# Softshrink in one operation per bank, inverse H transform in tiles of 64 rows, loops of the engines unrolled

## The chip, the cores and the metric

The kernel runs on one core of a Trainium2 chip. The metric is the device time of one execution in microseconds (us). Before the change it is 2272.13 us, the median of three runs (2271.08 to 2272.34).

## What is computed

A MetaFormer block on x of shape 4 x 64 x 64 x 384 in f32: a Fourier token mixer with a residual, then a feed-forward layer with a residual. Cut to what matters:

```python
xf = jnp.fft.rfft2(ln_c(x), axes=(1, 2), norm='ortho')          # real W transform, then complex H transform
o1r = gelu(xr @ w1[0] - xi @ w1[1] + b1[0]); o1i = gelu(xi @ w1[0] + xr @ w1[1] + b1[1])   # 8 blocks of 48
o2r = o1r @ w2[0] - o1i @ w2[1] + b2[0];     o2i = o1i @ w2[0] + o1r @ w2[1] + b2[1]
o2r, o2i = softshrink(o2r, 0.01), softshrink(o2i, 0.01)         # sign(v) * max(|v| - 0.01, 0)
x = x + jnp.fft.irfft2(o2r + 1j * o2i, s=(64, 64), axes=(1, 2), norm='ortho')   # inverse H, then inverse W
x = x + gelu(ln_t(x) @ w_in.T + b_in) @ w_out.T
```

## The kernel before

**Stages.** The 16384 tokens go in 32 batches of 512. Stage one takes a batch through the first normalisation and the W transform (`wdft`, L1056) and stores its spectrum to DRAM. Stage two takes a group of four frequency columns (`u` = 0 to 3), 32 groups in all, through the H transform (`hdft`), the two block-diagonal layers (`l1`, `l2`), the softshrink and the inverse H transform (`ihdft`, L1118), and stores the result to DRAM. Stage three takes a batch through the inverse W transform (`iw`, L1188), the residual, the second normalisation, a transpose (`xT`, L1193) and the two large products (`mm_up`, L1208, and `mm_down`, L1219).

**Order of the work.** It is written out by hand and is the same on every engine. First, nine batches of stage one run alone. Then come nine steps (`stage2`), each with group s of stage two and one batch of stage one: in the first half of a step TensorE does four rounds of H transform of group s, first layer of group s-1 and one column of the inverse H transform of group s-2; in the second half four rounds of second layer of s-1 and W transform. A short tail prepares the large weights and does the first batch of stage three up to its transposes. Last come 32 slots (`slot`), each with one batch of `mm_up` and `mm_down` in twelve rounds m; the small pieces of the other stages are put between them by the table `SIDE`: for each m, what stands after `mm_up` and what stands after `mm_down`. These pieces use PSUM banks 6 and 7 in turn, and each waits until the piece two places before it is evicted (`emptied`). Slots 0 to 13 have pieces of all stages, slots 14 to 22 no stage one, and slots 23 to 31 stage three alone. Groups 9 to 31 pass through slots 0 to 22, group 8 is finished in slot 0, and groups 0 to 7 belong to the steps and the tail. In groups 0, 8, 16 and 24 one more small product for the Nyquist column goes through every piece (L711, L1121).

**Loops.** `run_steps` and `run_slots` write the first and last steps and slots out; the middle ones are loops of the engines (`Fori`) of two steps or slots per pass: steps 3 to 6, slots 2 to 5, 8 to 13, 16 to 21 and 24 to 29.

**Softshrink and inverse H transform.** The second layer of a quarter q leaves a bank of 128 x 384: the partitions hold two columns of 64 rows each (`du`), and in the free direction lie four channel blocks of 48 real and 48 imaginary values. ScalarE writes relu(v - lam) of the bank to SBUF (`l2_relu`, L930). VectorE then takes min(v + lam, that) in four operations of 64 partitions x 192 (`shrink`, L701): one for each of du and real or imaginary, so that real rows land on partitions 0 to 63 of `z` and imaginary rows on 64 to 127. One matmul of 128 rows against `h_inv` then does a column of the inverse H transform:

```python
mm = pe.matmul(bk[:, 0:C], h_inv_dc if both else h_inv, z[:, u], start=True, stop=not both)   # L1118
```

ScalarE evicts each column (`ihdft_out`, L943). SyncE issues the DMAs: spectrum columns in (`load_cols`, L347), the shuffle between the H transform and the first layer (L355), the inverse spectrum out (L359). GpSimd does the small reciprocal roots of the normalisations, in the steps a part of the split of the first layer's output (L507), and twice a PARTITION_ALL_REDUCE of a maximum (L503, L519).

## Time and profile before

| | |
|---|---|
| median of three runs | 2272.13 us |
| all runs | 2271.08, 2272.13, 2272.34 us |
| span of the profiled execution | 2273.8 us |
| TensorE matmuls, busy | 2110.7 us (93%), 13340 records |
| TensorE weight loads, busy | 1249.7 us (55%) |
| VectorE, busy | 1341.5 us (59%), 2762 instructions |
| ScalarE, busy | 861.5 us (38%) |
| GpSimd, busy | 171.6 us (8%) |
| mean granted TensorE clock | 0.973 of full speed |

The profile holds no time of its own for the profiled execution beside its span; what lies around the span is therefore not known, and the span is 1.7 us above the median of the three runs. Durations of TensorE overlap: a matmul's record lasts longer than the distance to the next one's start, so sums of records say less than distances between starts. An f32 matmul of the program shows as two MATMUL records.

### The profile page before, as it was taken

To read this page: it belongs to the slowest core of one execution; us is meant where nothing else is said; L and a number is where in the kernel's file an instruction comes from. 1 tells how busy PE (TensorE), PEld (TensorE's weight loads), DVE (VectorE), ACT (ScalarE), POOL (GpSimd) and SP (SyncE) were. 2 spreads that over 40 slices of the span, in tenths; PEclk is the share of its full clock that TensorE was granted. 3 is DMA by queue.
4 is the path that set the end of the run, shared out by engine and by line. 5 is a ranking of instruction groups with operands and counts; after the bars stand their busy time and mean duration, and the time that the engine had idled before them with its cause. 6 is when DMAs were issued, how large, how long until landed. Compare 5 with 4: busy or idle time off the path is not lost.

```text
span 2273.8 us, 36318 instructions
## 1 busy us (share of the span) xinstructions
PE 2110.7 (93%) x13340; PEld 1249.7 (55%) x13340; DVE 1341.5 (59%) x2762; ACT 861.5 (38%) x1403; POOL 171.6 (8%) x307
## 2 busy tenths in 40 slices
PE   4567789999999999999999999999999999999999
PEld 2345555555555555555555555555555555555554
DVE  6678766566556656655665565555565554444543
ACT  5446643444444344444434333333333322222221
POOL 2123610000000000000000000000000000000000
PEclk8778889999999999999999999999999999999999
DMA  7756732323334223333323232332222122111100
GB/s 236 205 154 199 207 98 67 95 76 102 108 111 112 71 73 98 98 111 111 100 69 91 60 88 84 84 84 84 56 60 81 57 57 65 45 48 49 42 28 28
DMA packets 162901, 209.89 MB, mean 92 GB/s; under 512 B 20170, under 2 KB 154446, under 8 KB 162772
## 3 DMA queue, kind: packets, MB, share of 16 engines
q1 hardware_dynamic: 157568, 200.98, 31.4%
q10 hardware_dynamic: 5204, 7.11, 1.1%
q8 instruction: 91, 1.49, 0.3%
q14 instruction: 38, 0.31, 0.0%
HBM read 106.60 MB, written 75.50 MB: 80 GB/s over the span
## 4 chain that ended last, share of the span: by engine, by line
PE 68%; DVE 12%; issue 7%; DMA 7%; SPq 3%; ACT 2%; POOL 1%; DVEq 0%; ACTq 0%; POOLq 0%
PE bank L1208 26%; PE bank L1219 25%; PE bank L1062 7%; PE bank L1188 4%; DMA l1in<-gf 4%; DVE z L701 4%; PE bank L1118 3%; SPq L355 3%; PE bank L1193 2%; DVE x L789 2%; DVE region_out L781 1%; DVE stats L757 1%; DMA cols<-spectrum_w 1%; DVE gf L670 1%; DVE region_out L783 1%
## 5 line engine op out<-in xcount | busy, mean ns | idle before, releaser
L1219 PE MATMUL bank<-wout_hi,region_out 128*128 128x384 f16 x3072 | 811.3, 326 | 0.0
L1208 PE MATMUL bank<-region_in,win_hi 128*128 128x512 f16 x2304 | 686.7, 380 | 6.6 <-issue 5.7
L1039 ACT ACTIVATE region_out<-bank,bin_sb,down 128x512 f32<-128x512 f32 x384 | 298.1, 776 | 813.4 <-PE bank L1208 813.4
L1219 PE MATMUL bank<-wout_lo,region_out 128*128 128x384 f16 x1536 | 500.6, 326 | 2.6 <-issue 2.6
L1208 PE MATMUL bank<-region_in,win_lo 128*128 128x512 f16 x1152 | 437.3, 380 | 0.0
L1219 PEld LDWEIGHTS bank<-wout_hi,region_out 128*128 128x128 f16 x3072 | 300.3, 98 | 199.5
L1208 PEld LDWEIGHTS bank<-region_in,win_hi 128*128 128x128 f16 x2304 | 220.4, 98 | 235.7 <-issue 27.7
L783 DVE SCALAR_TENSOR_TENSOR region_out<-region_out,up 128x512 f16<-128x512 f32 x384 | 288.4, 751 | 13.7
L781 DVE TENSOR_SCALAR region_out<-region_out,up 128x512 f16<-128x512 f32 x384 | 184.3, 480 | 186.3 <-ACT region_out L1039 153.0
L701 DVE SCALAR_TENSOR_TENSOR z<-bank,lam,relu 64x192 f32<-64x192 f32 x512 | 212.6, 415 | 34.8 <-ACT relu L930 21.2
L1219 PEld LDWEIGHTS bank<-wout_lo,region_out 128*128 128x128 f16 x1536 | 150.3, 98 | 112.2 <-issue 22.5
L675 DVE SCALAR_TENSOR_TENSOR l2in<-o,sinv,l2in 96x512 f16<-96x512 f32 x128 | 97.7, 764 | 188.3 <-ACT l2in L923 174.8
L670 DVE SCALAR_TENSOR_TENSOR gf<-bank,gf 96x512 f16<-96x512 f32 x128 | 87.5, 684 | 184.1 <-ACT gf L910 184.0
L1208 PEld LDWEIGHTS bank<-region_in,win_lo 128*128 128x128 f16 x1152 | 112.7, 98 | 136.6 <-issue 0.8
L772 DVE TENSOR_TENSOR region_in<-bank,region_in 128x384 f16<-128x384 f32 x128 | 71.0, 557 | 178.4 <-ACT region_in L988 178.4
L1056 PE MATMUL bank<-x1n,mats 128*128 128x384 f32 x256 | 119.6, 576 | 34.7 <-ACT x1n L875 29.4
L1062 PE MATMUL bank<-mats,cols 128*96 128x128 f16 x1584 | 114.9, 225 | 30.3 <-DMA cols<-spectrum_w 24.5
L1062 PEld LDWEIGHTS bank<-mats,cols 128*96 128x96 f16 x1584 | 109.5, 128 | 59.4 <-issue 25.9
L1062 PE MATMUL bank<-l1in,w 97*96 97x256 f16 x768 | 109.5, 280 | 27.4 <-DMA l1in<-gf 27.4
L1062 PE MATMUL bank<-w,l2in 97*128 97x96 f16 x1536 | 95.3, 217 | 42.2 <-DVE l2in L675 21.7
L1062 PEld LDWEIGHTS bank<-w,l2in 97*128 97x128 f16 x1536 | 83.5, 104 | 91.1 <-DVE z L701 46.3
L930 ACT ACTIVATE relu<-bank,lam 128x384 f32<-128x384 f32 x128 | 73.9, 578 | 141.4 <-PE bank L1062 98.3
(92 smaller groups left out, 1743.6 us busy)
## 6 DMA issues: line engine op xcount, KB each, us to landing
x<-x_dram SPq DMA_DIRECT2D x36, 768.0 KB, 5.7
cols<-spectrum_w SPq DMA_DIRECT2D x32, 768.0 KB, 6.8
l1in<-gf SPq DMA_DIRECT2D x128, 192.0 KB, 3.9
inverse_h<-y SPq DMA_DIRECT2D x32, 768.0 KB, 4.0
region_in<-inverse_h SPq DMA_DIRECT2D x128, 192.0 KB, 4.3
out_dram<-x SPq DMA_DIRECT2D x32, 768.0 KB, 5.0
x1t<-x_dram SPq DMA_DIRECT2D x28, 768.0 KB, 6.9
spectrum_w<-y SPq DMA_DIRECT2D x92, 192.0 KB, 3.1
```

The source lines that it names most:

```text
L670: dve.scalar_tensor_tensor(lo, bk[0:PAIR, :], G_SCALE, hi, ALU.mult, ALU.subtract).then_inc(g_evac, 1)
L675: dve.scalar_tensor_tensor(lo, o1[0:PAIR, q % 2].rearrange("p (n f) -> p n f", n=2), sinv[0:PAIR, 0:1], hi, ALU.mult, ALU.subtract).then_i ...
L701: dve.scalar_tensor_tensor(dst.rearrange("p (n c) -> p n c", n=4), ps[f, :, o], lam[f, 0:1], above[f, :, o], ALU.add, ALU.min).then_inc(sh ...
L781: dve.tensor_scalar(h16[i][:, 0], h32[i], up[:, 2:3], None, ALU.mult).then_inc(h_hi, 1)
L783: dve.scalar_tensor_tensor(h16[i][:, 1], h32[i], up[:, 2:3], h16[i][:, 0], ALU.mult, ALU.subtract).then_inc(h_lo, 1)
L930: act.activation(relu[:, q % 2], bk[:, 0:4 * PAIR].rearrange("p (n k) -> p n k", n=4), ACT.Relu, bias=lam[:, 1:2]).then_inc(relu_done, 1)
L1039: act.activation(h32[m % HBUF], bank[m % 2][:, 0:NT], ACT.Gelu, bias=bin_sb[:, m:m + 1], scale=down[:, 0:1]).then_inc(gelu_done, 1)
L1056: pe.matmul(bk[:, 0:C], w_fwd, x1n[:, p, t], start=True, stop=True).then_inc(wdft_done, 1)
L1062: mm = pe.matmul(dst, a[:, sa], b[:, sb], start=i == 0, stop=i == 2)
L1188: pe.matmul(bk[:, 0:C], w_inv, v3[:, t], start=True, stop=True).then_inc(iw_done, 1)
L1208: mm = pe.matmul(bank[m % 2][:, 0:NT], w[:, k, hid], xa[:, s, k], start=(i == 0), stop=(i == last))
L1219: mm = pe.matmul(bank[2 + t][:, 0:C], h16[m % HBUF][:, s, t * P:(t + 1) * P], w[:, m], start=(m == 0 and part == 0), stop=(m == MT - 1 and ...
```

## The change

The softshrink of a bank becomes one operation of 128 partitions x 384; `z` keeps the layout of the bank (partitions are du and row; real and imaginary lie in the free direction). The inverse H transform contracts over row and over real and imaginary, so each column is now two accumulated matmuls of 64 rows, and two columns (du = 0, on partitions 0 to 63, and du = 1, on 64 to 127) are done together, into banks 6 and 7, with `tile_position` telling in which rows of the array each lies. In `SIDE` the four columns become two pairs (`PAIRED`), and the transposes and the last W transform move beside them. ScalarE evicts both columns of a pair one after the other. The loops of all engines are written out. The constant matrices grow from 6 to 9 blocks of 128 x 128 f32. Counts of semaphores follow; these lines are left out below.

```diff
-    ([(IH, 0), (WD, 3)], [(TR, 0)]),
-    ([(IH, 1), (TR, 1)], [(TR, 2)]),
-    ([(IH, 2), (TR, 3)], [(IH, 3)]),
+    ([(WD, 3), (TR, 0)], [(IH, 0), (IH, 1)]),
+    ([(TR, 1)], [(TR, 2)]),
+    ([(TR, 3)], [(IH, 2), (IH, 3)]),
 )
+PAIRED = (IH,)
...
-def run_steps(eng, steps, head, tail, body):
...
-    with eng.Fori(0, (steps - head - tail) // 2) as j:
-        for k in range(2):
-            body(j * 2 + (head + k), head + k)
...
+def run_steps(steps, body):
+    for s in range(steps):
         body(s, s)
...
+def run_slots(body):
+    for s in range(NBATCH):
         body(s, s)
...
             def shrink(g, q, bk):
...
-                for du in range(2):
-                    f = slice(du * H, (du + 1) * H)
-                    for r in range(2):
-                        o = slice(r * BS, (r + 1) * BS)
-                        dst = z[r * H:(r + 1) * H, 2 * m + du, hb * 4 * BS:(hb + 1) * 4 * BS]
-                        dve.scalar_tensor_tensor(dst.rearrange("p (n c) -> p n c", n=4), ps[f, :, o], lam[f, 0:1],
-                                                 above[f, :, o], ALU.add, ALU.min).then_inc(shrunk, 1)
+                dve.scalar_tensor_tensor(z[:, m, hb * 4 * PAIR:(hb + 1) * 4 * PAIR], bk[:, 0:4 * PAIR], lam[:, 0:1],
+                                         relu[:, q % 2].rearrange("p n k -> p (n k)"), ALU.add, ALU.min).then_inc(shrunk, 1)
...
             def ihdft_out(g, u, bk):
...
-                act.wait_ge(ihdft_done, g * UG + u + 1)
+                act.wait_ge(ihdft_done, g * UG + u // 2 * 2 + 2)
...
-                    if like >= 2:
-                        ihdft_out(s - 2, q, bank[6 + q % 2])
+                    if like >= 2 and q % 2 == 1:
+                        for u in (q - 1, q):
+                            ihdft_out(s - 2, u, bank[6 + u % 2])
...
-            def ihdft(g, u, bk):
-
-                if u == 0:
-                    pe.wait_ge(shrunk, (g + 1) * 16)
-                both = u == 0 and nyq(g)
-                mm = pe.matmul(bk[:, 0:C], h_inv_dc if both else h_inv, z[:, u], start=True, stop=not both)
...
+            def ihdft(g, m, banks):
+
+                pe.wait_ge(shrunk, g * 4 + 2 * m + 2)
+                if g >= 1 or m >= 1:
+                    pe.wait_ge(v_evac, g * UG + 2 * m)
+                z4 = z[:, m].rearrange("p (n r c) -> p r n c", n=NB, r=2)
+                both = m == 0 and nyq(g)
+                for r in range(2):
+                    for du in range(2):
+                        rows = slice(du * H, (du + 1) * H)
+                        mat = h_inv_dc if both and du == 0 else h_inv
+                        last = r == 1 and not (both and du == 0)
+                        mm = pe.matmul(banks[du][:, 0:C].rearrange("p (n c) -> p n c", n=NB), mat[rows, r], z4[rows, r],
+                                       start=r == 0, stop=last, tile_position=(du * H, 0))
+                        if last:
+                            mm.then_inc(ihdft_done, 1)
                 if both:
...
+                    for r in range(2):
+                        mm = pe.matmul(banks[0][:, 0:C].rearrange("p (n c) -> p n c", n=NB), h_inv_nyq[0:H, r], nyq4[:, r],
+                                       start=False, stop=r == 1, tile_position=(0, 0))
+                    mm.then_inc(ihdft_done, 1)
...
-                    if like >= 2:
-                        freed(v_evac, s - 2, q)
-                        ihdft(s - 2, q, bank[6 + q % 2])
+                    if like >= 2 and q % 2 == 1:
+                        ihdft(s - 2, q // 2, bank[6:8])
...
-                        if i >= 2:
-                            emptied(n, *work[i - 2][2:])
...
+                        paired = kind in PAIRED
+                        if paired and part % 2 == 1:
+                            continue
+                        for k in range(i, i + 1 + paired):
+                            if k >= 2:
+                                emptied(n, *work[k - 2][2:])
...
-N_MATS, N_MATS16 = 6, 3
+N_MATS, N_MATS16 = 9, 3
```

Three places show how the instructions move. The first is TensorE in the first half of step 2, which is a step of a Nyquist group, before the change: `mats,cols` is the H transform of group 2, `l1in,w_16` the first layer of group 1, `z,mats` a column of the inverse H transform of group 0 and `nyq_z,mats` its Nyquist term.

```order
L1062 MATMUL bank<-mats,cols 96x2x64 x12
L1062 MATMUL bank<-l1in,w_16 96x256 x6
L1118 MATMUL bank<-z,mats 128x384
L1121 MATMUL bank<-nyq_z,mats 128x384
L1062 MATMUL bank<-mats,cols 96x2x64 x12
L1062 MATMUL bank<-l1in,w_16 96x256 x6
L1118 MATMUL bank<-z,mats 128x384
L1062 MATMUL bank<-mats,cols 96x2x64 x12
L1062 MATMUL bank<-l1in,w_16 96x256 x6
L1118 MATMUL bank<-z,mats 128x384
```

The same place on TensorE in the changed kernel:

```order
L1034 MATMUL bank<-mats,cols 96x2x64 x12
L1034 MATMUL bank<-l1in,w_16 96x256 x6
L1034 MATMUL bank<-mats,cols 96x2x64 x12
L1034 MATMUL bank<-l1in,w_16 96x256 x6
L1097 MATMUL bank<-z,mats 128x384 x4
L1105 MATMUL bank<-nyq_z,mats 128x384 x2
L1034 MATMUL bank<-mats,cols 96x2x64 x12
L1034 MATMUL bank<-l1in,w_16 96x256 x6
L1034 MATMUL bank<-mats,cols 96x2x64 x12
L1034 MATMUL bank<-l1in,w_16 96x256 x6
L1097 MATMUL bank<-z,mats 128x384 x4
```

A pair of columns is now four matmuls of 64 rows in a row, after the second and after the fourth round; the third round's H transform stands behind one pair, as it stood behind two single columns.

The second place is ScalarE at the end of a slot with all stages (rounds 9 to 11), before the change. `region_out` is the gelu after `mm_up`, `y<-bank,z_down` the eviction of an inverse H column, `region_in` the first eviction of a transpose, `y<-bank` that of the W transform.

```order
L1039 ACTIVATE region_out<-bank,bin_sb,down 128x512
L943 ACTIVATE y<-bank,z_down 128x384
L882 ACTIVATE y<-bank 128x384
L988 ACTIVATE region_in<-bank 128x3x128
L1039 ACTIVATE region_out<-bank,bin_sb,down 128x512
L943 ACTIVATE y<-bank,z_down 128x384
L988 ACTIVATE region_in<-bank 128x3x128 x2
L1039 ACTIVATE region_out<-bank,bin_sb,down 128x512
L943 ACTIVATE y<-bank,z_down 128x384
L988 ACTIVATE region_in<-bank 128x3x128
L943 ACTIVATE y<-bank,z_down 128x384
```

The same place on ScalarE in the changed kernel:

```order
L1011 ACTIVATE region_out<-bank,bin_sb,down 128x512
L853 ACTIVATE y<-bank 128x384
L960 ACTIVATE region_in<-bank 128x3x128
L914 ACTIVATE y<-bank,z_down 128x384 x2
L1011 ACTIVATE region_out<-bank,bin_sb,down 128x512
L960 ACTIVATE region_in<-bank 128x3x128 x2
L1011 ACTIVATE region_out<-bank,bin_sb,down 128x512
L960 ACTIVATE region_in<-bank 128x3x128
L914 ACTIVATE y<-bank,z_down 128x384 x2
```

The evictions of the inverse H columns come in pairs, and the first transpose of the slot comes ahead of the first pair.

The third place is VectorE in the second half of step 1, before the change: `z` is the softshrink, `y` the low part of the W transform, `quarter_max` a maximum over a quarter of a large weight.

```order
L701 SCALAR_TENSOR_TENSOR z<-bank,lam,relu 64x192 x4
L610 TENSOR_TENSOR y<-bank,y 128x384
L634 TENSOR_REDUCE quarter_max<-region_in 128x1
L701 SCALAR_TENSOR_TENSOR z<-bank,lam,relu 64x192 x4
L610 TENSOR_TENSOR y<-bank,y 128x384
```

And in the changed kernel:

```order
L678 SCALAR_TENSOR_TENSOR z<-bank,lam,relu 128x384
L594 TENSOR_TENSOR y<-bank,y 128x384
L618 TENSOR_REDUCE quarter_max<-region_in 128x1
L678 SCALAR_TENSOR_TENSOR z<-bank,lam,relu 128x384
L594 TENSOR_TENSOR y<-bank,y 128x384
```

One operation stands where four stood; the order around it is as it was.

## Rows read from the trace of the kernel before

**Rows 1.** Windows by stage: us, busy by engine (instructions), granted clock, DMA share, GB/s.

```profile
0.00:77.50 77.50, 32.50 (x73) 16.79 (x74) 48.20 (x136) 40.26 (x77) 16.83 (x50) 0.81 0.76 229
77.50:311.40 233.90, 170.28 (x1395) 125.03 (x1396) 175.40 (x375) 132.22 (x232) 85.20 (x108) 0.81 0.64 174
311.40:1244.00 932.60, 899.88 (x5760) 530.80 (x5761) 570.57 (x1182) 382.66 (x624) 45.69 (x98) 1.00 0.34 94
```

**Rows 2.** Waits in slots 0 to 13: us in total, times, longest.

```profile
PE bank L1062 <- DMA l1in<-gf: 16.3, 15, 1.4
...
PE bank L1062 <- DVE z L701: 12.1, 14, 0.9
```

**Rows 3.** TensorE groups by line and shape: busy, mean ns | idle before, releasers.

```profile
L1208 PE MATMUL bank<-region_in,win_hi 128*128 128x512 f16 x2304 | 686.7, 380 | 6.6 <-issue 5.7 <-DVE region_in L772 0.9
...
L1219 PE MATMUL bank<-wout_lo,region_out 128*128 128x384 f16 x1536 | 500.6, 326 | 2.6 <-issue 2.6
...
L1118 PE MATMUL bank<-z,mats 128*128 128x384 f32 x256 | 107.2, 503 | 5.5 <-DVE z L701 3.1 <-DVE nyq_z L711 2.0 <-ACT y L943 0.2
```

**Rows 4.** Timeline of TensorE where the loop of slots 2 to 5 turns.

```profile
580.11 0.60 PE L1208 MATMUL bank<-region_in,win_hi 128*128 128x512 f16 x2 [2.05 <-issue]
```

**Rows 5.** VectorE groups by line and shape, columns as in rows 3.

```profile
L701 DVE SCALAR_TENSOR_TENSOR z<-bank,lam,relu 64x192 f32<-64x192 f32 x512 | 212.6, 415 | 34.8 <-ACT relu L930 21.2
...
L789 DVE SCALAR_TENSOR_TENSOR x<-bank,down,x 128x384 f32<-128x384 f32 x128 | 70.0, 609 | 2.3 <-PE bank L1219 2.3
```

**Rows 6.** Timeline of step 1, second half: start, us, engine, line, operation.

```profile
108.66 1.03 SPq L347 DMA_DIRECT2D cols<-spectrum_w  x1
...
108.83 1.75 DVE L701 SCALAR_TENSOR_TENSOR z<-bank,lam,relu 64x192 f32<-64x192 f32 x4
...
121.17 0.56 DVE L610 TENSOR_TENSOR y<-bank,y 128x384 f16<-128x384 f32 x1
...
122.29 0.56 PE L1062 MATMUL bank<-mats,cols 128*96 128x128 f16 x3
```

**Rows 7.** DMA issues on the page: count, KB each, us to landing.

```profile
cols<-spectrum_w SPq DMA_DIRECT2D x32, 768.0 KB, 6.8
```

**Rows 8.** Timeline of GpSimd behind its two PARTITION_ALL_REDUCEs.

```profile
41.84 0.19 POOL L483 TENSOR_TENSOR vpe<-mv,row 128x4 f32<-128x4 f32 x1 [8.34 <-issue]
...
151.10 0.39 POOL L519 PARTITION_ALL_REDUCE gmax<-amax  x1 [13.12 <-DVE amax L640]
158.90 2.03 POOL L507 TENSOR_TENSOR l2in<-o,sinv 96x512 f16<-96x512 f32 x2 [7.42 <-issue]
```

**Rows 9.** Timeline of step 4, and the start of step 5.

```profile
180.26 0.58 ACT L943 ACTIVATE y<-bank,z_down 128x384 f32<-128x384 f32 x1
...
181.56 0.69 DVE L670 SCALAR_TENSOR_TENSOR gf<-bank,gf 96x512 f16<-96x512 f32 x1 [0.63 <-ACT gf L910]
...
182.16 1.93 DVE L556 BATCH_NORM_STATS2 stats<-x1t 128x6 f32<-128x384 f32 x4
...
184.66 0.68 DVE L670 SCALAR_TENSOR_TENSOR gf<-bank,gf 96x512 f16<-96x512 f32 x1
...
196.00 0.87 PE L1062 MATMUL bank<-mats,cols 128*96 128x128 f16 x12 [1.15 <-DMA cols<-spectrum_w]
```

**Rows 10.** Timeline of the tail ahead of slot 0.

```profile
300.44 3.53 DVE L701 SCALAR_TENSOR_TENSOR z<-bank,lam,relu 64x192 f32<-64x192 f32 x8
...
301.97 0.20 POOL L497 TENSOR_TENSOR rstd<-vpe,row 128x4 f32<-128x4 f32 x1
...
304.00 1.65 DVE L766 TENSOR_SCALAR region_out<-x,mv,rstd 128x384 f32<-128x384 f32 x4
...
305.68 3.56 DVE L701 SCALAR_TENSOR_TENSOR z<-bank,lam,relu 64x192 f32<-64x192 f32 x8
```

**Rows 11.** The chain that ended last: start, us, what.

```profile
218.62 0.65 PE bank L1118 x2
...
403.26 1.95 PE bank L1219 x12
```

More of the change, by code:

```diff
@@ L127, in side_at @@
             if (mm, hh) == (m, half)]
-def run_steps(eng, steps, head, tail, body):
-    for s in range(head):
+def run_steps(steps, body):
+    for s in range(steps):
         body(s, s)
-    assert (steps - head - tail) % 2 == 0
-    with eng.Fori(0, (steps - head - tail) // 2) as j:
-        for k in range(2):
-            body(j * 2 + (head + k), head + k)
-    for s in range(steps - tail, steps):
-        body(s, s)
-def run_slots(eng, body):
-    for first in range(0, NBATCH, PER_IMG):
-        head, tail = (2 if first == 0 else 0), 2
-        for s in range(first, first + head):
-            body(s, s)
-        with eng.Fori(0, (PER_IMG - head - tail) // 2) as j:
-            for k in range(2):
-                body(j * 2 + (first + head + k), first + head + k)
-        for s in range(first + PER_IMG - tail, first + PER_IMG):
-            body(s, s)
+def run_slots(body):
+    for s in range(NBATCH):
+        body(s, s)
 def metaformer(nc, x, w1, b1, w2, b2, w_in, b_in, w_out, dft, dft16, signs, ones, out):
@@ L184, in metaformer @@
         mats = sb("mats", [P, N_MATS, P])
-        w_fwd, h_inv, w_inv, ident, h_inv_dc, h_inv_nyq = (mats[:, i, :] for i in range(N_MATS))
+        w_fwd, w_inv, ident = (mats[:, i, :] for i in range(3))
+        h_inv, h_inv_dc, h_inv_nyq = (mats[:, 3 + 2 * i:5 + 2 * i, :] for i in range(3))
         mats16 = sb("mats16", [P, N_MATS16, 2, P], F16)
@@ L464, in slot @@
                     store_group(g)
-            run_slots(sp, slot)
+            run_slots(slot)
             last = NBATCH - 1
@@ L541, in slot @@
                     rsqrt3(n + 1)
-            run_slots(pool, slot)
+            run_slots(slot)
         @block.vector
@@ L860, in slot @@
                     side(m, 1)
-            run_slots(dve, slot)
+            run_slots(slot)
             final(NBATCH - 1, (NBATCH - 1) % 2)
@@ L1047, in slot @@
                     side(m, 1)
-            run_slots(act, slot)
+            run_slots(slot)
         @block.tensor
@@ L1221, in mm_down @@
                     mm.then_inc(down_done, 1)
-            run_steps(pe, LEAD2, FIRST2, LAST2, stage2)
-            for u in range(UG):
-                freed(v_evac, LAST_G - 1, u)
-                ihdft(LAST_G - 1, u, bank[6 + u % 2])
+            run_steps(LEAD2, stage2)
+            for m in range(2):
+                ihdft(LAST_G - 1, m, bank[6:8])
             pe.wait_ge(win_in, 2 * DMA)
             pe.wait_ge(y_evac, (PRE1 + LEAD2) * TPB)
-            pe.wait_ge(shrunk, LAST_G * 16)
+            pe.wait_ge(shrunk, LAST_G * 4)
             for i in range(W_STEPS):
@@ L1288, in side @@
                     for kind, part, b, i in side_at(like, m, half):
-                        if i >= 2:
-                            emptied(n, *work[i - 2][2:])
-                        elif like == 0:
-                            pe.wait_ge(v_evac, LAST_G * UG + UG - 1 + i)
-                        else:
-                            emptied(n - 1, *before[i - 2][2:])
+                        paired = kind in PAIRED
[4 more added lines that the diff above has]
+                                emptied(n, *work[k - 2][2:])
+                            elif like == 0:
+                                pe.wait_ge(v_evac, LAST_G * UG + UG - 1 + k)
+                            else:
+                                emptied(n - 1, *before[k - 2][2:])
+                        both = (bank[b], bank[2 * SIDE_BANK + 1 - b])
                         if kind == WD:
@@ L1303, in side @@
                         if kind == IH:
-                            ihdft(n + LEAD2, part, bank[b])
+                            ihdft(n + LEAD2, part // 2, both)
                         if kind == NHD:
@@ L1319, in slot @@
                         pe.wait_ge(x1_done, TPB)
-                        for u in range(UG):
-                            freed(v_evac, LAST_G, u)
-                            ihdft(LAST_G, u, bank[6 + u % 2])
+                        for j in range(2):
+                            ihdft(LAST_G, j, bank[6:8])
                     side(m, 0)
@@ L1359, in dft_matrices @@
     two = np.eye(2)
-    mats = [np.kron(two, fwd) * Y_SCALE, h_inv, np.kron(two, inv), np.eye(P),
-            np.concatenate([re_part, hole], 1), np.concatenate([hole, re_part], 1)]
+    mats = [np.kron(two, fwd) * Y_SCALE, np.kron(two, inv), np.eye(P)]
+    for full_inv in (h_inv, np.concatenate([re_part, hole], 1), np.concatenate([hole, re_part], 1)):
+        mats += [np.tile(full_inv[r * H:(r + 1) * H], (2, 1)) for r in range(2)]
     forward = np.stack([h_fwd, np.concatenate([real, none]), np.concatenate([none, real])], 1) * DFT_SCALE
```

56 lines of the change are left out of this document (23 added, 33 removed).

## The prediction

> **What bounds the kernel now.** I read the windows by stage first [rows 1]. In slots 0 to 13 (311 to 1244 us) TensorE's matmuls are busy 899.88 of 932.60 us, at a granted clock of 1.00, which is the level of 2.4 GHz; VectorE is busy 570.57 us there. So a slot is as long as TensorE's work and its few gaps. In the nine steps and the tail (77 to 311 us) no engine is full: TensorE 170 and VectorE 175 of 234 us, at a mean clock of 0.81, which lies between the two levels. There a time is read from the chain of events in a step. The second view, the waits of slots 0 to 13 [rows 2], names the gaps that repeat: 14 waits of at most 0.9 us for the softshrink (12.1 us) and 15 for the shuffled input of the first layer (16.3 us). The third, TensorE's groups [rows 3], adds gaps without a releaser: 5.7 us ahead of L1208 and 2.6 us ahead of L1219. The timeline puts one of 2.05 us at 580.11 [rows 4], between slots 3 and 4, where the first loop over slots turns; the others stand at the two turns of the loop of slots 16 to 21. All differences below are taken from the profiled execution, whose span of 2273.8 us is 1.7 us above the median of the runs; I apply their sum to the median, 2272.1 us.
>
> **The softshrink.** Four operations of 415 ns become one [rows 5]. The nearest row for the new one is L789, the same operation on 128 x 384 with one operand in PSUM: 609 ns alone, 70.0 / 128 = 547 ns in a row. Eight old ones take 3.53 us [rows 10], so a bank takes 1.77 us and the change saves about 1.2 us of VectorE per bank. That is worth nothing by itself, only where somebody waits for it:
> - In the slots, the last quarter of the second layer waits some 0.9 us for a bank that the softshrink of the quarter before frees. 1.2 us less covers all of it: 12.1 us [rows 2], with 0.3 us to spare; next late there would be ScalarE's relu. The two waits of 1.0 us for the Nyquist softshrink [rows 3] go too, as the pair now stands half a round later. Together **-14.1**.
> - Step 1: VectorE works without a gap from 108.83 to 121.73 us, and the H transform of step 2 starts at 122.29, behind its last operation [rows 6]. Its input, issued at 108.66, lands after about 6.8 us [rows 7], at 115.5, so it doesn't take over. Four banks: -4.8.
> - Step 2 ends in a maximum for GpSimd. Behind its PARTITION_ALL_REDUCE GpSimd does nothing for 7.42 us, though its next inputs are there; the other one shows the same 8.34 us in a stretch without loops [rows 8], so it is no matter of the loop that begins there, and stays. It starts as soon as VectorE has the maximum, 4.8 us earlier once more: -4.8.
> - Steps 3 to 8 gain nothing: the H transform of each starts when its columns land (196.00 [rows 9]), and that DMA is issued behind the H transform's evictions, not behind the softshrink.
> - Tail: normalisation starts at 304.00 behind two banks of softshrink; the root that it needs is there at 302.17, so it gains 1.8. Two more banks stand behind it, 2.4 [rows 10]. Taken: -4.0. Stage two in all **-13.6**.
>
> **Loops.** The gaps at turns are 5.7 + 2.6 us [rows 3]. Written-out slots show none of them, and other turns show none. **-8.3**. Other engines gain nothing that TensorE would wait for.
>
> **The inverse H transform.** An f32 matmul of 128 x 384 shows as two records and takes 0.65 us [rows 11], 0.32 a record, where an f16 one takes 1.95 / 12 = 0.162. Two columns take 1.29 us. A pair is now four f32 matmuls of the same 384 columns, eight records, as half the rows don't shorten a stream. No row shows two tiles at work, so the price has bounds: 4 x 0.32 if the two tiles run side by side throughout, 8 x 0.32 = 2.58 if they don't. I take a value between them. The records of one tile stand two by two (tile 0, 0, 1, 1, 0, 0, 1, 1), and starts of matmuls in the trace rise in program order; a record can then overlap only with its neighbour of the other tile. Laid out in units of 0.32 us the starts are 0, 1, 1, 2, 2, 3, 3, 4, and the end is 5 units: 1.61 us, 0.32 more than now. To this comes whatever it costs to go from 128 rows to 64 and back. The shape changes in the trace (f32 to f16, 97 rows to 128) cost no gap, which is the lower bound. The upper bound is that the array runs empty: a matmul of 384 columns lasts 326 ns by its record [rows 3] against a distance of 162, so 0.164 each way, 0.33 a pair. I take 0.08, near the rows that show no gap. So a pair costs 0.40 more.
> - Slots: 24 groups x 2 pairs x 0.40 = 19.2; three Nyquist groups have one f32 matmul more, on one tile, 0.65 each: 2.0. **+21.2**. The transposes that moved now stand ahead of a pair that wants their banks. Their eviction (ScalarE's gelu and copy, then VectorE's subtraction) I cost at nothing, because `mm_down`, 1.95 us [rows 11], stands between; that cover is thin, some 0.2 us, and if it fails it costs a few tenths of a us a slot.
> - Steps 2 to 7: ScalarE now evicts two columns (0.58 each [rows 9]) ahead of the third H transform eviction, and that eviction (181.56 on VectorE) gates VectorE's statistics (182.16) and the last eviction (184.66 [rows 9]), behind which the DMAs go. 6 x (0.58 + 0.40) = 5.9. In the tail and in slot 0 the second pair waits until both columns of the first are evicted, 1.15 each: 2.3. **+8.2**.
> - Constants: 196 KB more at 229 GB/s [rows 1], ahead of the first matmul: **+0.9**, if nothing hides it.
>
> Sum: -14.1 - 13.6 - 8.3 + 21.2 + 8.2 + 0.9 = -5.7 us, so **2266.4 us**. What can be told from no change is about 0.2%, 4.5 us; the forecast lies just beyond it. With 0 and 0.33 for the change of rows the sum is -10 and +8.
>
> A rule speaks against the change. The Trainium skill, TensorEngine Tiling (Array Packing), section Key Properties, says that a change of the tiling mode drains the engine; no run here shows one. By that rule the upper bound of 0.33 us a pair would hold.
>
> **Rivals.**
> 1. *The tiles don't overlap*, so the change doesn't do what it says on TensorE. A pair takes 2.58 us, 1.29 more: 48 x 1.29 = 61.9 in the slots, 3.5 + 6 x 1.29 + 2.3 = 13.5 in the steps. -36.0 + 61.9 + 2.0 + 13.5 + 0.9 = +42.3: **2314.4 us**. For it: no row has two matmuls at once, and in the slots TensorE has no slack to take it up. Against it: the pairs write different banks from different partitions, so nothing in the program orders them. It turns the sign: the change breaks even at 0.51 us a pair.
> 2. *The array runs empty at each change of rows*, 0.65 us a pair in all: 31.2 + 2.0 in the slots, 9.7 in the steps. -36.0 + 43.8 = +7.8: **2279.9 us**. For it: TensorE's f32 pieces sit alone between f16 products, two changes a pair. Against it: no present change of shape costs a gap.
> 3. *Full overlap*: 0 more a pair. -36.0 + 2.0 + 5.8 + 0.9 = -27.3: **2244.8 us**. It would need the two tiles' records to start out of program order, or in another order than the program's.
>
> The drain of rival 2 is what the Trainium skill's rule (TensorEngine Tiling, Key Properties) would make of the time.
>
> **How the numbers follow.** The forecast has 0.50 (2256 to 2278: from the lower bound of the row change, less 6 us of error in the steps, to just below rival 2): 0.30 faster, 0.17 within 0.2%, 0.03 slower. Rival 1 has 0.25, all slower. Rival 2 has 0.12: 0.03 within, 0.09 slower. Rival 3 has 0.13, faster. Sums: faster 0.43, same 0.20, slower 0.37. Both signs hold much of the chance, so the range reaches to rival 1 and leaves out part of rivals 1 and 3: 2248 to 2316; the likeliest case's own range is 2256 to 2278.
>
> **What would show it.** Right: distances of 0.32 us between the records of one tile and none between a record and its neighbour on the other, pairs of 1.6 to 1.7 us from the first start to the next f16 start; no wait for the softshrink in slots 0 to 13; VectorE 140 us less busy; no unexplained gap at 580; slots 14 and 22 longer than before, by 0.8 us; step 2 starting 4.8 us earlier. Wrong: pairs of 2.6 us (rival 1), gaps on both sides of a pair (rival 2), or a new wait of TensorE for a transpose's bank ahead of a pair.

## The result, and the profile after

The changed kernel takes 2255.2 us (median of 4, 2253.7 to 2256.5) against 2271.6 us for the kernel before beside it: a ratio of 0.9924, 95% interval 0.9909 to 0.9940, or 16 us less. Timed once more beside the experiments (c0 below) the ratio was 0.9895 (0.9873 to 0.9916). The forecast of 2266.4 us had the sign, and 2255.2 lies inside its range of 2248 to 2316, just below the 2256 to 2278 of its likeliest case; the gain is some three times the forecast one, four times by the second comparison.

The windows by stage, as in [rows 1] (first column transform to slot 0, then slots 0 to 13), and slots 0 to 22 as a whole, after:

```profile
0.00:76.43 76.43, 30.85 (x72) 16.07 (x73) 48.30 (x136) 40.49 (x77) 16.86 (x50) 0.81 0.77 235
76.43:306.19 229.76, 175.51 (x1460) 128.61 (x1461) 138.68 (x265) 127.92 (x232) 84.45 (x108) 0.81 0.63 177
306.19:1226.31 920.12, 900.37 (x5885) 529.23 (x5885) 506.84 (x1010) 380.76 (x624) 47.36 (x98) 1.00 0.35 95
...
306.19:1793.62 1487.43, 1457.13 (x9620) 857.19 (x9620) 796.93 (x1554) 588.57 (x953) 59.98 (x125) 1.00 0.32 87
```

Slot 0 starts 5 us earlier, and slots 0 to 13 last 920.1 instead of 932.6 us, though TensorE is as busy as before: its gaps went, and its work grew. Slots 0 to 22, the ones with side work of stage two, lasted 1502.07 us before, as the window row of the section on softshrink shows. Slots 23 to 30 are unchanged at 50.6 us each. The waits of slots 0 to 13, for [rows 2]:

```profile
PE bank L1034 <- DMA l1in<-gf: 17.4, 14, 1.8
```

It is the one wait of a TensorE matmul left there that amounts to anything; the one for z is gone. The 16.3 us beside it in [rows 2] take in slot 14 as well; slots 0 to 13 alone had 15.0 us in 14 waits, so this wait grew by 2.4 us. TensorE's groups for [rows 3], then VectorE's softshrink for [rows 5] (512 operations, 212.6 us):

```profile
L1192 PE MATMUL bank<-region_in,win_hi 128*128 128x512 f16 x2304 | 685.8, 379 | 0.6 <-DVE region_in L743 0.6
L1203 PE MATMUL bank<-wout_lo,region_out 128*128 128x384 f16 x1536 | 500.5, 326 | 0.0
...
L1097 PE MATMUL bank<-z,mats 64*128 64x384 f32 x512 | 101.2, 514 | 6.3 <-ACT y L914 6.3
```

```profile
L678 DVE SCALAR_TENSOR_TENSOR z<-bank,lam,relu 128x384 f32<-128x384 f32 x128 | 78.5, 615 | 52.7 <-ACT relu L901 50.1
```

The gaps of 5.7 and 2.6 us at loop turns are gone, and the idle time ahead of the inverse H transform has another releaser, ScalarE's eviction. A pair of the inverse H transform between f16 products, on the timeline:

```profile
557.86 0.33 PE L1203 MATMUL bank<-wout_hi,region_out 128*128 128x384 f16 x1
558.11 1.56 PE L1097 MATMUL bank<-z,mats 64*128 64x384 f32 x8
559.61 0.60 PE L1192 MATMUL bank<-region_in,win_hi 128*128 128x512 f16 x2
```

Eight records fit into 1.56 us. In all, 1.75 us pass from the last f16 start ahead (557.86) to the next one behind (559.61).

The steps, answering to [rows 6], step 1's last wait and the start of step 2:

```profile
115.31 0.70 PE L1034 MATMUL bank<-w,nyq_l2in 97*64 97x96 f16 x12 [1.42 <-DVE z L678]
115.94 1.29 PE L1034 MATMUL bank<-mats,cols 128*96 128x128 f16 x11
```

Answering to [rows 9], step 5:

```profile
192.51 1.56 PE L1097 MATMUL bank<-z,mats 64*128 64x384 f32 x8
...
194.21 1.05 ACT L914 ACTIVATE y<-bank,z_down 128x384 f32<-128x384 f32 x2 [0.91 <-PE bank L1097]
195.15 0.58 ACT L881 ACTIVATE gf<-bank 96x512 f16<-96x512 f32 x1
...
195.77 0.69 DVE L654 SCALAR_TENSOR_TENSOR gf<-bank,gf 96x512 f16<-96x512 f32 x1 [1.83 <-ACT gf L881]
```

And the tail, answering to [rows 10]:

```profile
274.41 1.05 ACT L914 ACTIVATE y<-bank,z_down 128x384 f32<-128x384 f32 x2 [4.73 <-DMA inverse_h<-y]
...
275.61 2.93 PE L1097 MATMUL bank<-z,mats 64*128 64x384 f32 x8 [4.96 <-ACT y L914]
```

The reader is to see two things here. ScalarE's two evictions stand ahead of the third column transform's and VectorE waits 1.83 us for that, as forecast. And a pair in the tail, behind an eviction that waited for a store, took 2.93 us, nearly twice as long as in the slots: behind the wait of 4.96 us the granted clock was 0.50 from 275.61 to 278.54 us, the lower of the two levels, 1.2 GHz; the tail's mean was 0.79, the slots' 1.00.

### The profile page after: what moved, and what is told of

It reads as the page before. It is cut to its first block, busy times and chain, and to the rows that moved or that the text cites. A ratio compares the mean times of both kernels' runs of the same rounds, so it can differ in the third digit from the quotient of the medians.

```text
span 2254.3 us, 33785 instructions
## 1 busy us (share of the span) xinstructions
PE 2119.1 (94%) x13604; PEld 1249.3 (55%) x13604; DVE 1200.2 (53%) x2370; ACT 855.0 (38%) x1403; POOL 172.5 (8%) x307
## 4 chain that ended last, share of the span: by engine, by line
PE 79%; DMA 8%; DVE 5%; SPq 4%; issue 2%; ACT 2%; POOL 0%; ACTq 0%; DVEq 0%
PE bank L1192 30%; PE bank L1203 28%; PE bank L1034 9%; PE bank L1172 4%; PE bank L1097 4%; SPq L339 4%; DMA l1in<-gf 4%; PE bank L1028 2%; DMA cols<-spectrum_w 2%; PE bank L1177 2%; DVE x L760 1%; DVE gf L654 1%; DVE stats L540 1%; DMA region_in<-w_in_dram 1%; DMA spectrum_w<-y 1%
## 5 line engine op out<-in xcount | busy, mean ns | idle before, releaser
L754 DVE SCALAR_TENSOR_TENSOR region_out<-region_out,up 128x512 f16<-128x512 f32 x384 | 288.5, 751 | 13.6
L914 ACT ACTIVATE y<-bank,z_down 128x384 f32<-128x384 f32 x128 | 67.1, 575 | 148.1 <-PE bank L1097 131.0
L881 ACT ACTIVATE gf<-bank 96x512 f16<-96x512 f32 x128 | 75.5, 590 | 113.9 <-PE bank L1034 111.5
L594 DVE TENSOR_TENSOR y<-bank,y 128x384 f16<-128x384 f32 x128 | 68.4, 551 | 93.6 <-ACT y L853 93.6
```

What stands on the lines that cost most here:

```text
L754: dve.scalar_tensor_tensor(h16[i][:, 1], h32[i], up[:, 2:3], h16[i][:, 0], ALU.mult, ALU.subtract).then_inc(h_lo, 1)
```

## The experiments

Times are medians, ratios are against the kernel before run beside each, with 95% intervals; 0.2% is 4.5 us. The outputs of e2, e5 and e10 are not the reference's; these three price a part of the change and are no versions to use.

### What the two gains are worth alone

**e1: loops only.** In the kernel before, `run_steps` and `run_slots` become plain Python loops over all steps and slots:

```diff
...
-    with eng.Fori(0, (steps - head - tail) // 2) as j:
-        for k in range(2):
-            body(j * 2 + (head + k), head + k)
+    for s in range(steps):
+        body(s, s)
```

> The kernel before with the engines' loops over the steps and slots written out, and nothing else. Theory (the turn of a loop costs PE some 0.6 us, shown as idle time ahead of the first weights of wout_lo and of the filter's matmuls behind each turn): 8 to 9 us less than before, near 2263. Rival (the gaps lie in time that the slot would wait anyway, or the instructions that now stand in line have to be fetched and cost as much): within 1 us of before.

Measured: 2266.0 us, 0.9964 (0.9948 to 0.9981). The theory holds: slots 0 to 22 are 7.5 us shorter than before, where the gaps had been.

**e2: softshrink only.**

```diff
...
-                        dve.scalar_tensor_tensor(dst.rearrange("p (n c) -> p n c", n=4), ps[f, :, o], lam[f, 0:1],
-                                                 above[f, :, o], ALU.add, ALU.min).then_inc(shrunk, 1)
+                dve.scalar_tensor_tensor(z[:, 2 * m:2 * m + 2].rearrange("p u c -> p (u c)")[:, hb * 4 * PAIR:(hb + 1) * 4 * PAIR],
+                                         bk[:, 0:4 * PAIR], lam[:, 0:1], relu[:, q % 2].rearrange("p n k -> p (n k)"),
+                                         ALU.add, ALU.min).then_inc(shrunk, 1)
```

> The kernel before, loops kept and inverse H on 128 rows, with softshrink as one operation of 128 x 384 per bank. The inverse H matmul reads z in an order that is not the reference's, so the output's values are not its; the instructions and their shapes are those of before but for softshrink. Theory (VectorE's four operations per bank set the z wait in the slots and stretch the steps): 14 us less in the slots (12 of the z wait, 2 of the Nyquist wait) and 8 to 13 us less in stage two, so near 2247. Rival (VectorE sets neither, the waits come from ScalarE or from a transfer): within 3 us of before.

Measured: 2237.0 us, 0.9849 (0.9831 to 0.9867), some 35 us less, 10 more than the theory. The windows from the first column transform to slot 0 and of slots 0 to 22, of the kernel before and of e2:

```profile
77.46:311.37 233.91, 170.29 (x1395) 125.04 (x1396) 175.37 (x375) 132.22 (x232) 85.20 (x108) 0.81 0.64 174
311.37:1813.44 1502.07, 1452.33 (x9422) 860.54 (x9423) 900.91 (x1836) 590.56 (x953) 58.33 (x125) 1.00 0.31 87
```

```profile
75.08:296.16 221.08, 158.47 (x1395) 117.65 (x1396) 138.30 (x268) 130.25 (x232) 84.78 (x108) 0.88 0.65 184
296.16:1772.20 1476.04, 1443.49 (x9422) 862.09 (x9423) 801.31 (x1560) 590.59 (x954) 58.15 (x125) 1.00 0.31 88
```

The slots gave 26.0 us, not 14. A part of the difference is how the wait was read. TensorE ahead of the second layer, in one slot of the kernel before, and in the changed kernel:

```profile
485.86 0.81 PE L1056 MATMUL bank<-x1n,mats 128*128 128x384 f32 x2
486.77 0.68 PE L1062 MATMUL bank<-w,l2in 97*128 97x96 f16 x12
...
491.70 0.81 PE L1056 MATMUL bank<-x1n,mats 128*128 128x384 f32 x2
493.38 0.69 PE L1062 MATMUL bank<-w,l2in 97*128 97x96 f16 x12 [0.87 <-DVE z L701]
```

```profile
484.42 0.81 PE L1028 MATMUL bank<-x1n,mats 128*128 128x384 f32 x2
485.06 0.68 PE L1034 MATMUL bank<-w,l2in 97*128 97x96 f16 x12
```

Free of waits, the second layer starts 0.64 us behind the first start of the f32 pair (484.42 to 485.06). Before, it started 1.68 us behind it in one place, 1.04 us late, of which the column of idle time shows 0.87; and 0.91 us behind it in the other, 0.27 us late, of which it shows nothing. The f32 records are 486 ns long but follow each other at 322: the end that a wait is counted from lies 0.16 us beyond the point at which the next matmul could have started. Both places of slots 1 to 13 together, 26 distances, come to 17.0 us more than 0.322 us each; the wait view of slots 0 to 13 has 12.1. Another 4.5 us went in slot 0 (68.9 to 64.4 us, at a granted clock of 0.96 and 1.00, so in part by the clock). The Trainium skill, Perfetto Trace Analysis, section Tensor Engine Instruction (MATMUL, LD_WEIGHTS), says of such ends that "the TE profile time is a model, not a measurement"; the 486 ns of a record against the 322 ns to the next start agree.

Not all of the 26.0 us are softshrink's. e2 keeps the loops, yet the two gaps ahead of wout_lo in the loop of slots 16 to 21 (2.6 us in [rows 3], 3.0 by distances) aren't in its trace:

```profile
L1213 PE MATMUL bank<-wout_lo,region_out 128*128 128x384 f16 x1536 | 501.4, 326 | 0.0
```

Why they went is not shown. Between e1 and e10 below, both without loops, softshrink gives 24.3 us in slots 0 to 22 (1494.61 to 1470.31).

**e10: both,** the two edits above in one kernel.

> The kernel before with softshrink as one operation of 128 x 384 per bank and the loops written out, the inverse H transform over 128 rows and image by image as before; the inverse H matmul reads z in an order that is not the reference's, so the output's values are not its. Theory (softshrink and loops add up, -36 and -7): 43 us less than before, near 2232; what the row tiles and the pairs cost is then 26 us against the change as a whole, of which the run with full rows gave back 14 to 17, and 8 belong to the images going in pairs. Rival (the two overlap, as the full-rows run of 2239 says): 35 us less, near 2240, and the pairs cost nothing.

Measured: 2234.5 us, 0.9811 (0.9794 to 0.9829), 41 us less than the kernel before in the medians. They add up to within 2 us: in slots 0 to 22 31.8 us, against 26.0 and 7.5 apart, which count those two gaps twice. Windows as above, of e10:

```profile
74.39:303.16 228.77, 166.14 (x1395) 123.88 (x1395) 137.81 (x268) 130.89 (x231) 84.80 (x108) 0.84 0.62 179
303.16:1773.47 1470.31, 1441.37 (x9425) 862.16 (x9424) 800.75 (x1560) 593.00 (x954) 60.05 (x125) 1.00 0.32 88
```

So the changed kernel gave back 17.1 us in slots 0 to 22 (1487.43 against 1470.31) through the inverse H transform and the order around it; e5 parts the two.

### What the row tiles cost

**e5: full rows.** The pairs stay; each is two matmuls over 128 rows instead of four over 64:

```diff
-                for r in range(2):
-                    for du in range(2):
...
-                        mm = pe.matmul(banks[du][:, 0:C].rearrange("p (n c) -> p n c", n=NB), mat[rows, r], z4[rows, r],
-                                       start=r == 0, stop=last, tile_position=(du * H, 0))
+                for du in range(2):
+                    mat = h_inv_dc if both and du == 0 else h_inv
+                    mm = pe.matmul(banks[du][:, 0:C].rearrange("p (n c) -> p n c", n=NB), mat[:, du], z4[:, du],
+                                   start=True, stop=not (both and du == 0))
...
```

> The changed kernel with each pair of the inverse H transform as two matmuls over all 128 rows, as many columns as before and the same reading of z, in place of four over 64 rows; the values that come out mix the real and the imaginary parts of other channels and are not the reference's; the Nyquist term stays on 64 rows. Theory (a pair costs 0.30 us more than in the kernel before because TensorE goes from 128 rows to row tiles and back): 48 pairs at 0.296, 14 us less than the changed kernel, near 2241. Rival (the 0.30 us belongs to the reading of z in steps, or the wait ahead takes it up): within 2 us of 2255.

Measured: 2238.8 us, 0.9847 (0.9829 to 0.9864), 11 to 17 us less than the changed kernel by its two comparisons, around the theory's 14. Timeline of a pair in e5, and slots 1 to 22 of the changed kernel, of e5 and of e10:

```profile
566.29 0.33 PE L1200 MATMUL bank<-wout_hi,region_out 128*128 128x384 f16 x1
566.46 1.45 PE L1094 MATMUL bank<-z,mats 128*128 128x384 f32 x4
567.75 0.59 PE L1189 MATMUL bank<-region_in,win_hi 128*128 128x512 f16 x2
```

```profile
374.37:1793.62 1419.25, 1392.43 (x9210) 819.87 (x9208) 762.11 (x1484) 560.50 (x906) 56.34 (x118) 1.00 0.32 88
```

```profile
374.11:1778.97 1404.86, 1379.33 (x9033) 825.08 (x9032) 762.24 (x1484) 561.00 (x906) 56.38 (x118) 1.00 0.33 89
```

```profile
368.22:1773.47 1405.25, 1378.10 (x9030) 824.96 (x9029) 765.23 (x1489) 563.46 (x906) 56.40 (x118) 1.00 0.33 89
```

From f16 start to f16 start 1.46 us (566.29 to 567.75), against 1.75 with row tiles: 0.08 ahead of the first record and 0.21 to 0.22 from it to the next product. That is some 0.30 us a pair, 13.0 us for the 44 pairs of slots 1 to 22; the windows differ by 14.4, and most of the rest is a longer wait for l1in. e5 reads z in the same steps, so the rival that priced the reading is out; and it takes as long there as e10, where the columns go one by one, so the pairs as such cost nothing in these slots. The weight loads show where the 0.30 us lies, in the changed kernel and in e5:

```profile
558.11 0.95 PEld L1097 LDWEIGHTS bank<-z,mats 64*128 64x128 f32 x8 [0.32 <-issue]
559.60 0.11 PEld L1192 LDWEIGHTS bank<-region_in,win_hi 128*128 128x128 f16 x2 [0.55 <-issue]
```

```profile
566.29 1.00 PEld L1094 LDWEIGHTS bank<-z,mats 128*128 128x128 f32 x4
567.42 0.10 PEld L1189 LDWEIGHTS bank<-region_in,win_hi 128*128 128x128 f16 x1
```

In e5 the pair's first weights are loaded 0.16 us ahead of its first matmul, beside the product before, and the next product's 0.32 us ahead. With row tiles neither load starts more than 0.005 us ahead of its matmul, in all 46 pairs.

**e4: pairs twice.** The four matmuls are issued twice in a row (`for again in range(2):` around the loops, the second counting).

> The changed kernel with the four matmuls of each pair of the inverse H transform issued twice in a row; the output is that of once. Theory (0.30 us is paid once per change between 128 rows and row tiles): 8 more steps of 0.161 us each, 1.29 us a pair, 48 pairs: 62 us more, near 2317. Rival 1 (0.30 us is paid by every run of eight records, whatever stands ahead of it): 1.59 us a pair, 76 more, near 2331. Rival 2 (the pair is hidden in waits): under 50 more.

```profile
644.94 0.33 PE L1204 MATMUL bank<-wout_hi,region_out 128*128 128x384 f16 x1
645.19 2.85 PE L1098 MATMUL bank<-z,mats 64*128 64x384 f32 x16
647.98 0.61 PE L1193 MATMUL bank<-region_in,win_hi 128*128 128x512 f16 x2
```

Measured: 2326.6 us, 74 more than c0. The expectation counted the 48 pairs of slots 0 to 22 only; 16 more stand ahead of them. So the total can't be held against it, but the distance can: from f16 to f16 3.04 us against 1.75, 1.29 us for eight more records, that is four steps of 0.322 with two tiles in each. Slots 1 to 22 give 1.294 us a pair against c0. The 0.30 us is paid once for going to row tiles and back, not by the records; rival 1 of this experiment (1.59 a pair) is out.

**e3: the other order.** `for du` stands outside `for r`, so that one tile's matmuls are issued ahead of the other's.

> The changed kernel with the two matmuls of the first row tile issued ahead of the two of the second, where they took turns. Theory (the two tiles have queues of their own, so their records start 6 to 7 ns apart in any order of issue): no change, 2255. Rival 1 (the records start in the order of the program, and only neighbours of the other tile overlap): of some 15 intervals 7 double, 0.65 us a pair more, 48 pairs, near 2286. Rival 2 (the tiles overlap only while they alternate, else each runs by itself): 1.29 us a pair more, 2317.

```profile
565.35 0.33 PE L1203 MATMUL bank<-wout_hi,region_out 128*128 128x384 f16 x1
565.61 1.57 PE L1097 MATMUL bank<-z,mats 64*128 64x384 f32 x8
567.11 0.61 PE L1192 MATMUL bank<-region_in,win_hi 128*128 128x512 f16 x2
```

Measured: 2251.2 us, 0.9903 (0.9883 to 0.9923), and pairs of the same length to 0.01 us. In the trace the records still start in twos, 12 to 15 ns apart here and 6 to 7 ns in the changed kernel; from two to two it is 0.32 us, 0.42 behind the first. On one tile alone records don't start together: the four of a Nyquist term in the changed kernel stand 0.32 us apart.

```profile
309.62 1.45 PE L1105 MATMUL bank<-nyq_z,mats 64*128 64x384 f32 x4
```

So the two that start together belong to the two tiles, which run side by side in both orders of issue.

### Does softshrink keep its worth behind the row tiles?

**e9: softshrink in four,** in the changed kernel, with z in the changed layout (and the Nyquist one in two):

```diff
...
-                dve.scalar_tensor_tensor(z[:, m, hb * 4 * PAIR:(hb + 1) * 4 * PAIR], bk[:, 0:4 * PAIR], lam[:, 0:1],
-                                         relu[:, q % 2].rearrange("p n k -> p (n k)"), ALU.add, ALU.min).then_inc(shrunk, 1)
+                for du in range(2):
+                    f = slice(du * H, (du + 1) * H)
+                    for r in range(2):
+                        o = slice(r * BS, (r + 1) * BS)
+                        dve.scalar_tensor_tensor(zq[f, :, o], ps[f, :, o], lam[f, 0:1], relu[f, q % 2][:, :, o],
+                                                 ALU.add, ALU.min).then_inc(shrunk, 1)
```

> The changed kernel with softshrink as before, four operations over 64 rows per bank, and the Nyquist one as two; z keeps the changed layout, and the loops stay written out, the inverse H transform in row tiles. Theory (softshrink is worth about as much behind row tiles as before them, 36 us): near 2288, slower than the kernel before by 12. Rival (part of the 36 us belonged to pairs of images not standing side by side, so that softshrink is worth less here): 2275 or less.

Measured: 2278.8 us, 1.0012 (1.0000 to 1.0024), between the two. Undoing it costs the changed kernel 20 to 27 us, by the two comparisons of that kernel. The z wait is back but smaller:

```profile
496.93 0.81 PE L1038 MATMUL bank<-x1n,mats 128*128 128x384 f32 x2
498.13 0.68 PE L1044 MATMUL bank<-w,l2in 97*128 97x96 f16 x12 [0.40 <-DVE z L684]
```

1.20 us instead of 1.68, 0.56 us late instead of 1.04. A part of it is seen on VectorE: between 380 and 1750 us, 336 such operations kept it busy for 125.4 us, 0.37 each, and in the kernel before for 139.7, 0.42 each. One operation is as long as before (413 and 416 ns), but here they overlap: within a bank starts lie 0.33, 0.43 and 0.34 us apart, before 0.44 to 0.45. What lets them overlap is not shown: the partitions that the output lies on and the order of its columns changed together. Whether the pairs of images have a part, as the rival said, stays open.

### ScalarE in the steps

**e7: evictions later.** ScalarE evicts the first pair of a step behind the next `hdft_out`, the third of the step, in place of ahead of it; the second pair stays where it was.

> The changed kernel with ScalarE, in the steps, taking out each pair of the inverse H transform behind the next result of the column transform in place of ahead of it. Theory (ScalarE waits for the pair while the result of the column transform lies ready, 0.6 us in each of six steps, and this is on the path): 2 to 4 us less, near 2252. Rival (the steps go by the all-reduce and the transfer of the columns, so ScalarE's order changes nothing): within 1 us of 2255.

Measured: 2256.0 us, 0.9910 (0.9889 to 0.9931), no gain beside c0 with 0.9895. The rival holds: 0.58 us a step of ScalarE, which the forecast put on the path, isn't seen there, or is smaller than stage two's own spread, for which the changed kernel was run again.

**c0: the changed kernel again.**

> The changed kernel once more, as the measure for the kernels beside it and of how far stage two repeats. The first two experiments put the loops at 7 us and softshrink alone at 36, together 43, and the change gained 17. Theory: 2255, and the part from the first column transform of the steps to slot 0 lasts 227 to 231 us, as in the runs so far of the changed kernel and of its two variants. Rival (the run with the order of the matmuls changed, 2251, was this kernel on another day): 2251.

```profile
74.30:297.58 223.28, 169.61 (x1460) 124.24 (x1461) 137.56 (x266) 127.89 (x232) 84.78 (x108) 0.83 0.65 183
297.58:1783.27 1485.69, 1456.70 (x9621) 857.15 (x9621) 797.14 (x1554) 589.48 (x953) 60.18 (x125) 1.00 0.32 88
```

Measured: 2252.4 us (2245.8 to 2253.9). Neither number of the theory was met: the time is nearer the rival's 2251, and the part ahead of slot 0 took 223.3 us, below 227 to 231. The same code took 229.76 us there in the first profile, and slots 0 to 22 repeat to 1.7 us. Single profiles don't settle terms of a few us in stage two.

### The wait that is left

**e6: first layer later.** In the changed kernel the wait for l1in comes 20 times between 400 and 1700 us, 24 us in all. The order of the side work:

```diff
-    ([], [(L1, 0)]),
-    ([(L1, 1)], [(L1, 2), (IW, 0)]),
-    ([(L1, 3), (IW, 1)], [(IW, 2), (NL1, 0)]),
+    ([], []),
+    ([(L1, 0), (IW, 0)], [(L1, 1), (IW, 1)]),
+    ([(L1, 2), (IW, 2)], [(L1, 3), (NL1, 0)]),
```

> The changed kernel with the side work of the slots in another order: the first layer's matmuls stand half a round later, with those of the inverse W transform, and nothing else is moved. Theory (the 1.0 to 1.7 us ahead of the first layer in each of 23 slots is a transfer that comes late, 28 us in all, and half a round, about 5 us, covers it): 23 to 28 us less than the changed kernel, near 2229. Rival 1 (what is later because of it, the second layer and softshrink, becomes the wait): a new wait in the place of the old, within 5 us of 2255. Rival 2 (the transfer comes as much later, since what starts it is later too): the wait stays at 1.0 to 1.7 us.

**e8: first layer later, the rest spread.** With `([(L1, 0)], [(L1, 1), (IW, 0)])`, `([(L1, 2), (IW, 1)], [(L1, 3), (NL1, 0)])` and `([(IW, 2), (WD, 0)], [(IW, 3), (L2, 0)])`.

> The changed kernel with the first layer half a round later and the inverse W transform's second to fourth parts moved with it, its first part kept in its place, so that at most two pieces stand in a half round. Theory (the wait for l1in goes, and what the half-round move cost in the experiment before was the residual of the inverse W transform, which waited behind the first layer's work on VectorE): the 28 us of the l1in wait go and no more than 5 come back, near 2229. Rival (any shift of the first layer moves its eviction against the inverse W transform's residual, so the wait comes back there): 2253 or slower.

**e11: the store first.** e8, with `sp.dma_start(out_tiles[n - 1], ...)` and its wait moved ahead of the shuffle of l1in.

> The kernel of the run before last but two (first layer half a round later, at most two pieces in a half round) with SyncE storing the finished image ahead of the shuffle of l1in, so that the image to be loaded into its buffer can start earlier. There the l1in wait was gone, and a wait of the inverse W transform's residual for the load of x, 22 us in all, stood in its place; the load starts when the store has landed, 5.2 us behind its issue, and the store was issued 3.7 us behind the end of the image's last sum. Theory (the two waits were one behind the other, and the store's place in the queue sets the second): the load lands 3 to 4 us earlier, the 22 us go, near 2232. Rival (the store, ahead of the shuffle, makes l1in as much later, or its transfer slows the shuffle's): a wait for l1in or for x comes back, 2250 or more.

Measured: 2353.7 us (1.0353, 1.0323 to 1.0382), 2258.5 us (0.9917, 0.9899 to 0.9936) and 2259.3 us (0.9927, 0.9909 to 0.9946). What TensorE waited for from 400 to 1700 us, in the changed kernel, e6, e8 and e11:

```profile
PE bank L1034 <- DMA l1in<-gf: 24.2, 20, 1.8
```

```profile
PE bank L1172 <- DVE x L723: 70.6, 19, 5.0
```

```profile
PE bank L1172 <- DVE x L723: 22.2, 18, 2.3
```

```profile
PE bank L1034 <- DMA l1in<-gf: 22.1, 20, 2.5
```

All three theories fell. With the first layer later, the residual of the inverse W transform waits instead, for an image that SyncE loads behind the store of an earlier one; with the store first, the shuffle stands behind it on SyncE and lands 4.7 us behind its issue, where the changed kernel has 3.9. Two transfers are due within a few us, and each move makes the other one late. e6 lost more than its wait: in its slots 1 to 22, with idle times of up to 5 us, the mean granted clock was 0.97 where the changed kernel has 1.00, and TensorE was busy 45.5 us longer with the same matmuls (1437.95 against 1392.43 us). Of the versions with the reference's output none beats the changed kernel by more than its two comparisons differ.

## Why the forecast was right in sign and short in size

- **Softshrink in the slots, -14.1.** Right wait, wrong size: 17.0 us at the two places of slots 1 to 13 by distances between starts, and 26.0 us in slots 0 to 22 as a whole (e2), 3.0 of them gaps of the loops. The term took the column of idle time, and no gain for slot 0.
- **Stage two, -13.6.** Step 1 gave 5.4 us from column transform to column transform (30.34 us before, 24.97 after) for the forecast 4.8; the stretch with the maximum, from the column transform at 145.99 us to that at 176.07, gave 2.2 for another 4.8 (3.2 in c0); why it fell short stays open. The two steps behind it lost 2.5 and 1.5, and the tail was 1.7 us longer (0.1 in c0), where -4.0 for softshrink and a cost for the pairs had been forecast. Softshrink alone gave 12.8 us in e2 and, between e1 and e10, 7.1.
- **Loops, -8.3.** Right: 7.5 us in slots 0 to 22, 6.8 in the medians (e1). The gaps went whole, and the wait for l1in in these slots grew from 24.4 to 27.5 us.
- **Inverse H transform in the slots, +21.2.** This is the step that failed. Its 0.32 us of stagger was 0, as two tiles' records start together in either order of issue (e3), and its 0.08 us for the change of rows was 0.30 (e5, e4). Two errors of opposite sign left 0.30 of the 0.40 us a pair; that the term came near is luck. Of the 17.1 us, slots 1 to 22 have 14.0: 13.0 for 44 pairs, and the rest is near the 1.3 for the longer Nyquist term of two groups, which the forecast had right at 0.65 each. The other 3.1 stand in slot 0 (68.18 us against 65.06 in e10), with a Nyquist term, four pairs and the wait for evictions named in the next term. Rival 3 had the right overlap and rival 2 the right order of price for the change of rows; no case joined them.
- **Steps and tail, +8.2.** Not separable. In slot 0 the second pair did wait for the first one's evictions, 1.29 us for the forecast 1.15. In the steps the evictions stand where the forecast put them, but moving them gained nothing (e7).
- **Constants, +0.9.** Not seen: the first column transform starts at 76.43 us, 1.0 earlier than before.

So the sum of -5.7 us was 10.7 short of the first comparison. In slots 0 to 22 the forecast had -1.2 and the profile -14.6: softshrink gave 11.9 more, the inverse H transform cost 4.1 less (17.1), the loops gave 0.8 less, and the two gains together 1.7 less than apart, as e2 had counted two of the loops' gaps. Stage two and its neighbours took 2.7 of that back.

Most of its signs came: no wait for z in slots 0 to 13, VectorE 141 us less busy (1200.2), no gap at the loop's turn, step 2 6.4 us earlier, 1.0 of it from ahead of step 0, and slots 14 and 22 longer, by 0.5 and 0.6 us for the 0.8. The pair from its first start to the next f16 start was 1.50 us, not 1.6 to 1.7.

The forecast chose its stagger from the rule that starts rise in program order, which had only been seen on one tile. The Trainium skill, TensorEngine Tiling (Array Packing), Key Properties, says that different tiles can load weights and multiply in parallel, and the Trainium skill, TensorE: Matmul & The Clock Gate, Part 3: Packing small matmuls, section The mechanism, draws them some 4 ns apart; the 6 to 7 ns here agree in kind. The Trainium skill's rule in TensorEngine Tiling (Array Packing), Key Properties, that a change of the tiling mode drains the engine, agrees with e4, e5 and the weight loads that don't start ahead, and the 0.30 us lies by the 0.33 that the forecast had worked out from rows as its upper bound.

## What to carry to other kernels

Read a TensorE wait as the distance between starts, less the distance that the same pair of shapes has where nothing waits; the idle column counts from the record's end and loses 0.16 us behind each f32 matmul of 384 columns. Price row tiles by the visit: tiles side by side in both orders tried, plus here 0.30 us to go there and come back, at the granted clock of 1.00, so put as many matmuls as there are into one visit. And where a transfer is the last wait, look for the next one on its queue before moving the work that waits.

## What the runs showed of the hardware that was not expected

- A matmul pair on two row tiles costs its own stream once (1.29 us for 4 x 384 f32 columns on two tiles) and 0.30 us for the change of rows and back; at either change the weights are not loaded ahead.
- Four softshrink operations over 64 x 192 in a row overlapped, 0.33 to 0.43 us from start to start, where input and output lay on the same partitions and in the same order (e9), and hardly where half of the output went to the other half of the partitions in another order, 0.44 to 0.45 (before). One takes 413 to 416 ns in both.
- The granted clock from the first column transform to slot 0 differed between profiles of one kernel, 0.81 and 0.83 for the changed one, and with it the time, 229.8 and 223.3 us; e2, the shortest with 221.1, had 0.88.
